# Opening stage of a fused twelve-stage network: loads on two queues, maxima placed ahead of the weight row's product

### What does this kernel compute?

```
def _L0_xattn_ref(encoder_hc, decoder_hq, w_sim, b_sim, W_qv, b_qv):
    w1, w2, w3 = (w_sim[:d], w_sim[d:2 * d], w_sim[2 * d:])
    Sim = (encoder_hc @ w1)[:, :, None] + (decoder_hq @ w2)[:, None, :] \
        + jnp.einsum('bid,bjd->bij', encoder_hc * w3, decoder_hq) + b_sim[0]
    A = jax.nn.softmax(Sim, axis=2)
    hq_hat = jnp.einsum('bij,bjd->bid', A, decoder_hq)
    Batt = jax.nn.softmax(jnp.max(Sim, axis=2), axis=1)
    hc_bar = jnp.einsum('bi,bid->bd', Batt, encoder_hc)[:, None, :]
    hc_hat = jnp.broadcast_to(hc_bar, encoder_hc.shape)
    feats = jnp.concatenate([encoder_hc, hq_hat, encoder_hc * hq_hat, encoder_hc * hc_hat], axis=-1)
    return feats @ W_qv + b_qv
...
x = x + _L0_xattn_ref(_layernorm(x, axis=-1), ctx_1024, L0_xattn_w_sim, L0_xattn_b_sim, L0_xattn_W_qv, L0_xattn_b_qv)
```

### What does the change do?

The context quarters are issued on the sync queue right after x. Four small loads (`first`, `cols`, `mask_by_row`, `rows0`) are issued on ScalarE's queue instead. On VectorE each maximum follows its quarter of scores, and the weight row's product comes after the third maximum. The reduction over the four maxima is negated in the same instruction, and the separate multiplication by -1 is gone. The product that finds whether any position is unmasked comes after the first quarter of scores, and the VectorE operation on its result after the second maximum; TensorE waits for it at the first weighted sum. The fill of TensorE after the centring has 6 matmuls instead of 12. Two of ScalarE's four copies of ones come at the end of the stage.

```diff
--- before.py
+++ after.py
@@ -310,18 +310,18 @@
             if tag == "l2x":
                 load("rows_l2x", keys_r["l2x"][96:SHOWN, :, :].bitcast(F32), keys_r["l1x"][96:SHOWN, :, :].bitcast(F32))
 
-        def load(name, dst, src, scattered=False):
+        def load(name, dst, src, scattered=False, queue=nc.sync):
             load_n[name] = load_n.get(name, 0) + 16
-            nc.sync.dma_start(dst, src, allow_slow_non_contiguous=scattered).then_inc(loads[name], 16)
-
-        def load_part(name, tile, source, first, last, pack):
+            queue.dma_start(dst, src, allow_slow_non_contiguous=scattered).then_inc(loads[name], 16)
+
+        def load_part(name, tile, source, first, last, pack, queue=nc.sync):
 
             at_ = [sum(w for _, w in pack[:i]) for i in range(len(pack) + 1)]
             c = slice(at_[first], at_[last])
             if source is dram["rows"]:
-                load(name, tile[:, c], source[c].partition_broadcast(P))
+                load(name, tile[:, c], source[c].partition_broadcast(P), queue=queue)
             else:
-                load(name, tile[:, c], source[:, c])
+                load(name, tile[:, c], source[:, c], queue=queue)
 
         def loaded(eng, name):
             eng.wait_ge(loads[name], {"node": 64, "keys_l1x": 16 * 16, "keys_l2x": 12 * 16}.get(name, 16))
@@ -329,12 +329,8 @@
         @on("sp")
         def _(sp):
             load("x", xs[:, 0, :], dram["x"])
-            load("first", tiles["first"][:, :], dram["first"])
-            load("cols", tiles["cols"][:, :], dram["cols"])
-            load("mask_by_row", mask_t[:, :], dram["mask"].rearrange("o (p c) -> (o p) c", c=16))
             for b in QUARTERS:
                 load(f"ctxT{b}", ctxT[:, b * BANK:(b + 1) * BANK], dram["ctxT"][:, b * BANK:(b + 1) * BANK])
-            load_part("rows0", rows_t, dram["rows"], 0, 2, ROWS)
             load_part("w_a0", tiles["w_a"], dram["w_a"], 0, 5, W_A)
             load("ctx", values, dram["ctx"])
             load_part("const0", tiles["const"], dram["const"], 0, 10, CONST)
@@ -746,13 +742,14 @@
             tag = "l0x"
             norm_plan(tag)
             T.plan("l0x.xn.turned")
-            V.plan("l0x.q", "l0x.xn.T", "hidden", "mask.min", "center")
+            V.plan("l0x.q", "l0x.xn.T", "hidden", "mask.min", "center", "mask")
             G.plan("prelude", "wide", "pairs")
-            A.plan(*(("shown", t) for t in range(4)))
-            T.plan(*((tag, "s", b) for b in QUARTERS), ("centred", 0), "mask.any", "l0x.row")
-            V.plan("l0x.max", "l0x.t", "l0x.rowmax", (tag, "e", 0), "mask", "l0x.row", (tag, "e", 1), "l0x.batt", (tag, "e", 2),
+            A.plan(("shown", 0), ("shown", 1))
+            T.plan((tag, "s", 0), "mask.any", *((tag, "s", b) for b in range(1, NB)), ("centred", 0), "l0x.row")
+            V.plan("l0x.max", "l0x.t", "l0x.rowmax", (tag, "e", 0), "l0x.row", (tag, "e", 1), "l0x.batt", (tag, "e", 2),
                    "l0x.f", "l0x.prod", "l0x.d", "l0x.x")
-            A.plan((tag, "x", 0), (tag, "x", 1), "l0x.rowexp", (tag, "x", 2), (tag, "x", 3), ("centred", 0), (tag, "e", 3))
+            A.plan((tag, "x", 0), (tag, "x", 1), "l0x.rowexp", (tag, "x", 2), (tag, "x", 3), ("centred", 0), (tag, "e", 3),
+                   ("shown", 2), ("shown", 3))
             T.plan((tag, "t", 0), (tag, "t", 1), (tag, "pv", 0), "l0x.batt", (tag, "t", 2), (tag, "pv", 1), "l0x.bar",
                    (tag, "t", 3), (tag, "pv", 2), "l0x.y0", (tag, "pv", 3), "l0x.y")
             s = small4
@@ -782,6 +779,7 @@
                     evacuated(pe, c)
                     if c == 0:
                         loaded(pe, "ctx")
+                        pe.wait_ge(V.sem, V.at("mask"))
                     for j in range(4):
                         t = 4 * c + j
                         m = mm(ps[:, 7, 0:P], values[:, t, 0:P], probsT[:, c, j * P:(j + 1) * P], t == 0, t == KT_N - 1)
@@ -799,17 +797,18 @@
                 for b in QUARTERS:
                     loaded(pe, f"ctxT{b}")
                     mm(ps[:, b, :], tA[:, :], ctxT[:, b * BANK:(b + 1) * BANK]).then_inc(T.sem, T.now((tag, "s", b)))
+                    if b == 0:
+                        pe.wait_ge(V.sem, V.at("mask.min"))
+                        mm(ps[:, 7, 400:401], one[:, :], masked_t[:, 16:17]).then_inc(T.sem, T.now("mask.any"))
                 loaded(pe, "w_a0")
                 pe.wait_ge(V.sem, V.at("center"))
                 centred_tensor(pe, 0, 4)
-                mm(ps[:, 7, 400:401], one[:, :], masked_t[:, 16:17]).then_inc(T.sem, T.now("mask.any"))
-                fill(12)
+                fill(6)
                 pe.wait_ge(V.sem, V.at("l0x.t"))
                 tr(row, s[:, 2:3]).then_inc(T.sem, T.now("l0x.row"))
                 fill(4)
                 turn(0)
                 turn(1)
-                pe.wait_ge(V.sem, V.at("mask"))
                 product(1, 0, xnT, True, False)
                 weigh(0)
                 pe.wait_ge(V.sem, V.at("l0x.row"))
@@ -846,18 +845,23 @@
                     V.sem, V.now("mask.min"))
                 loaded(dve, "first")
                 nc.vector.tensor_scalar(center[:, :], ident, 1.0 / P, None, ALU.subtract).then_inc(V.sem, V.now("center"))
-                loaded(dve, "rows0")
-                vl(dve, nc.vector.tensor_tensor_reduce(tC[:, :], xn[:, :], at["w1"], 1.0, 0.0, ALU.mult, ALU.add,
-                                                       s[:, 0:1]))
-                nc.vector.tensor_tensor(s[:, 1:2], s[:, 0:1], at["b_sim"], ALU.add)
-
                 for b in QUARTERS:
                     dve.wait_ge(T.sem, T.at((tag, "s", b)))
                     m = nc.vector.tensor_reduce(small[:, b:b + 1], ps[:, b, :], AX.X, ALU.max)
+                    if b == 1:
+                        dve.wait_ge(T.sem, T.at("mask.any"))
+                        nc.vector.tensor_scalar(seen[:, 0:1], ps[:, 7, 400:401], P - 0.5, float(1.0 / np.sqrt(P)), ALU.is_lt,
+                                                ALU.mult).then_inc(V.sem, V.now("mask"))
+                    if b == 2:
+                        loaded(dve, "rows0")
+                        vl(dve, nc.vector.tensor_tensor_reduce(tC[:, :], xn[:, :], at["w1"], 1.0, 0.0, ALU.mult, ALU.add,
+                                                               s[:, 0:1]))
+                        nc.vector.tensor_tensor(s[:, 1:2], s[:, 0:1], at["b_sim"], ALU.add)
                 vl(dve, m)
-                vl(dve, nc.vector.tensor_reduce(small[:, 4:5], small[:, 0:NB], AX.X, ALU.max))
-                nc.vector.tensor_scalar(nmax[:, 0:1], small[:, 4:5], -1.0, None, ALU.mult).then_inc(V.sem, V.now("l0x.max"))
-                nc.vector.tensor_tensor(s[:, 2:3], s[:, 1:2], small[:, 4:5], ALU.add).then_inc(V.sem, V.now("l0x.t"))
+                nc.vector.tensor_reduce(nmax[:, 0:1], small[:, 0:NB], AX.X, ALU.max, negate=True).then_inc(
+                    V.sem, V.now("l0x.max"))
+                dve.wait_ge(V.sem, V.at("l0x.max"))
+                nc.vector.tensor_tensor(s[:, 2:3], s[:, 1:2], nmax[:, 0:1], ALU.subtract).then_inc(V.sem, V.now("l0x.t"))
                 dve.wait_ge(T.sem, T.at("l0x.row"))
                 nc.vector.tensor_reduce(s[0:1, 4:5], row, AX.X, ALU.max, negate=True).then_inc(V.sem, V.now("l0x.rowmax"))
 
@@ -866,9 +870,6 @@
                     nc.vector.tensor_copy(probsT[:, c, :], ps[:, 5 + c % 2, :]).then_inc(V.sem, V.now((tag, "e", c)))
 
                 evacuate(0)
-                dve.wait_ge(T.sem, T.at("mask.any"))
-                nc.vector.tensor_scalar(seen[:, 0:1], ps[:, 7, 400:401], P - 0.5, float(1.0 / np.sqrt(P)), ALU.is_lt,
-                                        ALU.mult).then_inc(V.sem, V.now("mask"))
                 dve.wait_ge(A.sem, A.at("l0x.rowexp"))
                 vl(dve, nc.vector.reciprocal(s[0:1, 6:7], s[0:1, 5:6]))
                 nc.vector.tensor_scalar(tC[0:1, :], tC[0:1, :], s[0:1, 6:7], None,
@@ -897,10 +898,17 @@
 
             @on("act")
             def _(act):
-                act.wait_ge(G.sem, G.at("one"))
-                for t in range(4):
+                load("first", tiles["first"][:, :], dram["first"], queue=nc.scalar)
+                load("cols", tiles["cols"][:, :], dram["cols"], queue=nc.scalar)
+                load("mask_by_row", mask_t[:, :], dram["mask"].rearrange("o (p c) -> (o p) c", c=16), queue=nc.scalar)
+                load_part("rows0", rows_t, dram["rows"], 0, 2, ROWS, nc.scalar)
+
+                def shown(t):
                     nc.scalar.copy(keys_r["l1x"][96:128, t, :].rearrange("p (a b) -> p a b", b=P),
                                    bc(one[96:128, :], 1, [32, KT_N, P])).then_inc(A.sem, A.now(("shown", t)))
+                act.wait_ge(G.sem, G.at("one"))
+                shown(0)
+                shown(1)
                 act.wait_ge(V.sem, V.at("l0x.max"))
 
                 def weight(b):
@@ -917,6 +925,8 @@
                 centred_scalar(act, 0, 4)
```

(2 more changed lines are left out.)

### Where does the old version spend its time?

How to read it: one execution, slowest core, us unless ns; L and a number is a source line. 1 busy time by engine, 2 the same in 40 slices (tenths; PEclk the granted TensorE clock), 3 DMA queues, 4 the chain that set the end, 5 groups by cost and what they waited for, 6 DMA issues and landing times.

```text
span 492.8 us, 9807 instructions
## 1 busy us (share of the span) xinstructions
PE 457.6 (93%) x3919; PEld 370.8 (75%) x3919; DVE 318.0 (65%) x789; ACT 249.4 (51%) x494; POOL 73.9 (15%) x156
## 2 busy tenths in 40 slices
PE   6899998999777899999998999799999999999897
PEld 4768874656565778655657899689899998989797
DVE  1556699887547746988237644658777787655534
ACT  6345567778012366666713544556555765612031
POOL 5231242000034132000032035200000000001000
PEclk9999999999998999999999999989999999999999
DMA  6917406800389253000056000000000000039000
GB/s 226 416 50 161 100 0 124 156 2 2 86 326 386 100 178 86 1 1 2 1 213 258 1 2 2 0 1 1 0 1 1 1 1 1 1 128 384 3 0 7
DMA packets 10275, 42.05 MB, mean 85 GB/s; under 512 B 2642, under 2 KB 5354, under 8 KB 8042
## 3 DMA queue, kind: packets, MB, share of 16 engines
q1 hardware_dynamic: 8503, 32.75, 20.5%
q0 software_dynamic: 1728, 8.68, 4.7%
HBM read 34.75 MB, written 0.09 MB: 71 GB/s over the span
## 4 chain that ended last, share of the span: by engine, by line
PE 66%; DVE 15%; issue 7%; ACT 4%; DMA 4%; POOL 2%; SPq 1%; POOLq 0%; DVEq 0%; ACTq 0%
PE banks L292 59%; PE banks L295 7%; DVE peaks L1546 2%; DMA p_rows<-in_rows 2%; DMA region<-in_tree_f,leaf_no 1%; DMA region<-in_tree_q,leaf_no 1%; ACT probs L2694 1%; DVE region L1831 1%; DVE small L2612 1%; POOL mv L421 1%; DVE nmax L557 1%; SPq L315 1%; DVE probs L1831 1%; ACT probs L585 1%; DVE weights_lo L2622 1%
## 5 line engine op out<-in xcount | busy, mean ns | idle before, releaser
L1546 DVE TENSOR_REDUCE peaks<-banks 128x1 f32<-128x1024 f32 x56 | 65.9, 1218 | 2.3 <-PE banks L292 0.8
L292 PE MATMUL banks<-identb 128*128 128x128 bf16 x778 | 53.9, 219 | 0.6 <-DVE mv L404 0.6
L2612 DVE TENSOR_REDUCE small<-banks 128x1 f32<-128x1024 f32 x32 | 39.1, 1221 | 21.2 <-PE banks L292 21.0
L292 PEld LDWEIGHTS banks<-identb 128*128 128x128 bf16 x778 | 48.5, 99 | 5.1 <-issue 1.9
L2694 ACT ACTIVATE probs<-banks,nmax,rooted 128x1024 f32<-128x1024 f32 x32 | 38.4, 1204 | 24.1 <-DVE nmax L2616 23.5
L2703 ACT CAST weights_hi<-banks 128x512 fp32r<-128x512 f32 x64 | 35.1, 589 | 26.1 <-PE banks L295 23.5
L295 PE MATMUL banks<-p_first,probs 128*128 128x128 f32 x321 | 45.3, 279 | 1.7 <-ACT probs L585 1.1
L2622 DVE TENSOR_TENSOR weights_lo<-banks,weights_hi 128x512 fp32r<-128x512 f32 x64 | 41.5, 683 | 7.6 <-ACT weights_hi L2703 7.6
L1635 ACT ACTIVATE region<-banks,seen 128x512 f32<-128x512 f32 x64 | 38.3, 699 | 10.4 <-PE banks L292 10.3
L295 PEld LDWEIGHTS banks<-p_first,probs 128*128 128x128 f32 x321 | 37.2, 142 | 8.1 <-ACT probs L585 2.5
L1635 ACT ACTIVATE region<-banks 128x512 f32<-128x512 f32 x64 | 34.0, 606 | 14.9 <-PE banks L292 14.0
(11 more groups left out here) (511 smaller groups left out, 914.9 us busy)
## 6 DMA issues: line engine op xcount, KB each, us to landing
region<-in_w_l2f SPq DMA_DIRECT2D x1, 4096.0 KB, 15.4
region<-in_w_l3f SPq DMA_DIRECT2D x1, 4096.0 KB, 13.3
region<-in_w_b SPq DMA_DIRECT2D x1, 3076.0 KB, 13.5
values<-in_ctx SPq DMA_DIRECT2D x2, 1024.0 KB, 7.6
region<-in_w_l0f SPq DMA_DIRECT2D x1, 2048.0 KB, 18.3
keys_l1x<-shared SPq DMA_DIRECT2D x8, 256.0 KB
keys_l2x<-probsT SPq DMA_DIRECT2D x8, 256.0 KB, 5.1
region<-in_w_l3d SPq DMA_DIRECT2D x1, 2048.0 KB, 17.0
```

The lines of the kernel that those rows point to most:

```text
L292: return nc.tensor.matmul(o, lhsT, rhs, start=start, stop=stop)
L1546: nc.vector.tensor_reduce(peaks[:, h // 4 % 2, i:i + 1], ps[:, 2 * a:2 * a + 2, :], AX.XY, ALU.max, negate=True).then_inc(VM.sem, VM.now(( ...
L2612: return nc.vector.tensor_reduce(small[:, half:half + 1], ps[:, 2 * half:2 * half + 2, :], AX.XY, ALU.max)
```

### How long did it take before?

| | us |
|---|---|
| time before, median of 3 runs | 495.98 (495.47 to 497.89) |
| span of the profiled execution | 492.8 |
| TensorE busy | 457.6 (93%) |
| VectorE busy | 318.0 (65%) |
| ScalarE busy | 249.4 (51%) |
| GpSimd busy | 73.9 (15%) |

### What was predicted before the run?

The prediction took VectorE's order in the opening stage to bound the kernel. The first transposes would start 2.9 us earlier and everything later keep its length: 495.98 - 2.9, about 493.1 us, range 491.5 to 495.0 us.

### Faster or slower?

Run time went down by 0.81%.

The changed kernel takes 491.3 us (median of 11 runs, 488.04 to 492.6) against 495.26 us for the kernel before, timed alternately with it (11 runs, 492.3 to 497.89). The ratio is 0.9919 with a 95% interval of 0.9893 to 0.9945: 0.8% faster, 4.0 us.

The account below looks back on a forecast made before the run.

Parts of the forecast that it names:

- VectorE's order as the bound: Opening stage: the four maxima, 2.47 us together, stand behind the weight row's product, which waits 5.86 us for its transfer.
- The scores: Opening stage: the last quarter's scores start about 1.4 us earlier, near 8.6 us, so the maxima end near 10.5 us.
- The centring weights: Opening stage, TensorE: issued 1.9 us earlier, they let the centring product start at 11.4 to 11.9 us, transposes about 13.2.
- The context values: Before the first weighted sum: issued 1.9 us earlier, they land near 13.8 us, just before that sum wants them.
- The copies of ones: The two moved behind the opening stage should fit ScalarE's idle time before the next attention's keys; no size given.
- The way to a slower kernel: Scalar-queue small loads delay identity or columns by 3 us or more, late ones hold ScalarE: about 499 us, chance 0.04.

### Why was the prediction right in its direction and too small in its size?

The prediction was 493.1 us, 2.9 us gained, with a range from 491.5 to 495.0 us; the kernel takes 491.3 us, 4.0 us gained. Of the 1.8 us between the two times, 0.7 us is the baseline: the prediction subtracted from 495.98 us, the median of three runs, and timed beside the change the kernel before took 495.26 us. The main cause of the gain is the loads: the context quarters issued first, with the identity, the columns and the mask issued by the scalar queue beside them. With the loads alone changed and every engine's order left as it was, the kernel took 490.84 us, a ratio of 0.9913, where the whole change has 0.9919; the stage's result was written 4.08 us earlier, where the whole change has 4.41 us. With the orders on the engines alone changed, and all loads as before, the ratio was 0.9959, 1.0 us by estimate at an equal clock.

- **VectorE's order as the bound: wrong.** The prediction said that the kernel is bound by VectorE's order, which has the weight row's product (it reads the small load `rows0`) ahead of the four maxima, and it read VectorE's 5.86 us wait for that load as a fault of the order. The order made it a wait, but the late landing made it long. With the loads alone changed, the product still stood ahead of the maxima and ran at 6.49 us, 5.5 us earlier than before, when the scores did not need VectorE yet. With the whole change but the product put back ahead of the maxima, the kernel took 490.5 us, which four runs do not tell from the change.
- **The scores: right in the mechanism, the size 0.5 us off.** The last quarter's scores were to start near 8.6 us. They started at 9.11 us, and the last maximum ended at 10.97 us instead of 10.5. The first context quarter was issued 1.41 us earlier (2.58 to 1.17 us), but the last scores came 0.87 us earlier.
- **The centring weights: the step that failed.** These 512 KB (`w_a0`) were to land between 11.4 and 11.9 us and to hold TensorE at the product that centres them, so that the transposes of the softmax weights would start at 13.2 us. The step moved the issue by 1.9 us and kept at least the 8.3 us to landing. They landed after 7.3 us, at 10.35 us, just when TensorE had done the scores, and held nothing; the transposes started at 12.03 us. That is 1.2 of the 1.5 us by which the stage's 4.41 us exceed the 2.9 us predicted. The time to landing is not a property of the load. In eight traces, one of each kernel, it was 8.3 and 8.0 us with all loads as before, 7.0 us with the context first and the weight row's load still on the sync queue, 6.6 to 7.7 us in the three kernels with all of the change's loads, and 5.9 and 6.6 us in the two that moved the weight row's load alone. Three kernels with the same loads differ by 1.1 us, so single traces do not show which move shortened it by how much. Why the last of its data comes so late in the old order was not shown.
- **A term left out.** The test for masks stood on VectorE between the first copy of transposed weights and TensorE's next product. With it moved up, the time from the first transposes to the first weighted sum fell from 1.84 to 1.43 us, and 0.3 us of that are left at the stage's result (8.50 to 8.20 us behind the transposes). With the loads alone changed it stayed at 8.50 us.
- **The context values: right that they hold nothing.** They were to land near 13.8 us and landed at 12.8 us (issued at 3.52 us, 9.3 us to landing), before the first weighted sum at 13.46 us. At 13.8 us they would have held it by 0.3 us.
- **The copies of ones: right, and worth more than was said.** ScalarE makes the last two from 17.67 to 21.36 us and then idles 2.11 us until the next stage's keys. All of the lead but 0.04 us was still there 100 us later, so nothing in that stretch gave it back. With the loads alone changed, all four copies ran ahead of the exponentials, to 11.20 us, where the maximum was ready at 10.66 us.
- **The way to a slower kernel: present, but small.** The columns took 4.0 us to land on the scalar queue instead of 2.0 on the sync queue, and the operation that makes the query started 0.16 us later (5.04 to 5.20 us). In one trace it was larger: where the weight row's load alone was on the scalar queue, issued in the same moment as x, x took 3.1 us instead of 2.0. With that load held back until x had landed, x took 1.9 us, but the timed runs were no faster.

What sets the stage now is the context itself: the chain runs from the issue of its last quarter over 6.49 us of transfer to the last scores, the last maximum and the exponentials.

The Trainium skill's page "DMA: Bandwidth & Descriptors", section "Issuing engines are not separate DMA queues", says that loads of different issuing engines interleave on the same 16 DMA engines, and that issuing from several at once saves only the issuing time, "usually small relative to the DMA itself". One trace is in line with the first half: x, with nothing ahead of it on its own queue, took 3.1 us instead of 2.0 where the weight row's load was issued beside it on the other. On the second half, the issuing time is not small here: three issues of about 0.47 us, 1.4 us, stood ahead of the context, whose quarters take 3.8 to 6.5 us to land in the changed kernel. Where these three were put back, with every engine's order as in the change, the ratio was 0.9952 and 0.9998.

### What carries over to other kernels?

When an engine waits long for a small load, ask first why the load is late: issue what the critical chain needs ahead of everything, and let another queue issue the small loads beside it. A new order on the waiting engine is then an insurance against a late landing, here about 1 us of the 4. And don't carry a load's time from issue to landing over to another place in the queue: here the same 512 KB took 5.9 to 8.3 us in eight traces. When a gain is below 1%, compare executions at the same granted clock before a cause is read from their medians.

### What did the runs show of the hardware that was not expected?

- In one trace, with a broadcast load of 64.5 KB issued on the scalar queue in the same moment as x, x took 3.1 us to land on the sync queue and the identity behind it 3.0 us; with the broadcast held back until x had landed they took 1.9 and 1.8 us. A plain load of 64 KB (the identity) in that place, as in the changed kernel, left x at 2.0 us.
- Landings scatter between executions of kernels with the same loads: 4.3, 5.8 and 7.1 us for the weight row's load. One trace is one draw, and a cause that shifts by 1 us in a single trace needs the timed runs beside it.
- One of two profiled executions lost 1.38 us of its lead in a stretch of 60 us where the mean granted clock was 0.94 instead of 0.97. Whole executions of one program, the kernel before, had mean clocks from 0.983 to 1.0: the three at 0.983 took 496.64 to 498.98 us, and the four at 0.997 or above 492.58 to 494.08 us. That is as much as the gain that was being judged.
